# Slots handed out batch by batch with early scatters, and one folded projection in the second attention

## The diff under test

Every expert gets a region of the row table of its own, wide enough for all tokens, so a slot no longer depends on how many tokens the other experts receive. Choosing and numbering happen in four batches of 16 tiles, woven between the groups on VectorE; a running count (`taken`) is carried from batch to batch, and TensorE forms the ranks of a batch by 17 small matmuls. The table is no longer zeroed; instead 18 (first layer) or 16 (second) further indirect scatters write rows of zeros behind each region's end. The expert loop reads the row at which its tile begins from a table that `finish` computes. ScalarE writes normalised rows straight into `xn` where they went through a buffer and a DMA, and SyncE issues the group loads where GpSimd did. Two of four buffers of the first attention are zeroed by VectorE in the routing and two by VectorE at the start of the attention; GpSimd zeroed all four. In the second layer GpSimd issues 48 of its scatters during the routing. The second attention forms `keyed = (Wk^T Wq)^T x` with a weight that is multiplied out once, and scores `x` against it: one projection in place of two.

```diff
-ROWS = FT * (NT0 + 1)
+REGION = TOKENS + FT
...
+        nc.vector.tensor_tensor(self.spare_of_lane[:], const[:, C_TB:C_TB + n].unsqueeze(2).to_broadcast([P, n, FT // P]),
+                                const[:, C_LANE:C_LANE + FT // P].unsqueeze(1).to_broadcast([P, n, FT // P]), ALU.add)
+        nc.vector.tensor_scalar(jump, self.padded[:], -1.0, float(REGION), ALU.mult, ALU.add)
...
+        chained(nc.vector.tensor_tensor(passed[:, :, 0:E - 1], passed[:, :, 0:E - 1],
+                                        jump[:, 0:E - 1].unsqueeze(1).to_broadcast([P, n, E - 1]), ALU.mult))
+        chained(nc.vector.reduce_sum(row, passed[:, :, 0:E - 1], AX.X))
+        chained(nc.vector.tensor_tensor(row, row, const[:, C_TB:C_TB + n], ALU.add))
+        chained(nc.vector.tensor_scalar(to_spare, row, -1.0, float(E * REGION), ALU.mult, ALU.add))
+        chained(nc.vector.tensor_tensor(to_spare, to_spare, passed[:, :, E - 1], ALU.mult))
+        chained(nc.vector.tensor_tensor(row, row, to_spare, ALU.add))
+        nc.vector.tensor_copy(self.row_of_tile[:], row[0:1, :])
+        chained(nc.vector.scalar_tensor_tensor(self.slot_of_lane[:], row.unsqueeze(2).to_broadcast([P, n, FT // P]), float(tag),
+                                               const[:, C_LANE:C_LANE + FT // P].unsqueeze(1).to_broadcast([P, n, FT // P]),
+                                               ALU.add, ALU.add))
...
+            def keep_logits(g, i):
+                dve.wait_ge(logit_ready, g + 1)
+                nc.vector.tensor_copy(logits[:, size * g:size * (g + 1), :], logit_ps[i][:]).then_inc(logit_read, 1)
+            def choose(b, i):
+                tiles = slice(many * b, many * (b + 1))
+                wide = lambda a: a.unsqueeze(2).to_broadcast([P, many, E])
+                rev = const[:, C_REV:C_REV + E].unsqueeze(1).to_broadcast([P, many, E])
+                dve.wait_ge(logit_read, 2 * b + 2)
+                for top, hot in ((top1, kept1[i]), (top2, kept2[i])):
+                    these = logits[:, tiles, :] if hot is kept1[i] else base[:]
+                    chained(nc.vector.reduce_max(top[:, tiles], these, AX.X))
+                    chained(nc.vector.tensor_tensor(score[:], these, wide(top[:, tiles]), ALU.is_ge))
+                    chained(nc.vector.tensor_tensor(score[:], score[:], rev, ALU.mult))
+                    chained(nc.vector.reduce_max(first[:], score[:], AX.X))
+                    chained(nc.vector.tensor_tensor(hot[:], score[:], wide(first[:]), ALU.is_equal))
+                    if hot is kept1[i]:
+                        chained(nc.vector.scalar_tensor_tensor(base[:], hot[:], -3.0e38, logits[:, tiles, :], ALU.mult, ALU.add))
+                nc.vector.tensor_tensor(hits[i][:], kept1[i][:], kept2[i][:], ALU.add).then_inc(hits_ready, 1)
+            def number(b, i):
+                tiles = slice(many * b, many * (b + 1))
+                dve.wait_ge(counts_ready, b + 1)
+                chained(nc.vector.tensor_tensor(base[:], rank_ps[i][:, 0:many, :],
+                                                taken[:, 0:E].unsqueeze(1).to_broadcast([P, many, E]), ALU.add))
+                chained(nc.vector.tensor_tensor(taken[:, 0:E], taken[:, 0:E], rank_ps[i][:, many, :], ALU.add))
+                for k, hot in enumerate((kept1[i], kept2[i])):
+                    chained(nc.vector.tensor_tensor(score[:], base[:], hot[:], ALU.mult))
+                    chained(nc.vector.reduce_sum(first[:], score[:], AX.X))
+                    nc.vector.tensor_copy(routing.slot[k][:, tiles], first[:])
+                    nc.vector.tensor_scalar(xn[:, tiles, F_SLOT + k], first[:], float(tag), None, ALU.add)
+                    last = nc.vector.tensor_scalar(xn[:, tiles, F_SHIFT + k], const[:, C_TOK + many * b:C_TOK + many * (b + 1)],
+                                                   float(k), None, ALU.add)
+                    if k == 0:
+                        chained(last)
+                last.then_inc(slots_ready, 1)
+                dve.wait_ge(slots_ready, b + 1)
+            for member, semaphore in zero_first:
+                nc.vector.memset(member[:].bitcast(F32), 0.0).then_inc(semaphore, 1)
+            for t in range(groups + 4):
+                if live(t): take_group(t, t % 2)
+                if live(t - 1): inverse_root(t - 1, (t - 1) % 2)
+                if live(t): moments(t, t % 2)
+                if t == 3:
+                    if const_loaded is not None:
+                        dve.wait_ge(*const_loaded)
+                    chained(nc.vector.tensor_copy(taken[:], const[:, C_RUN:C_RUN + E + 1]))
+                if live(t - 5) and t % 2: number((t - 5) // 2, (t - 5) // 2 % 2)
+                if live(t - 3): keep_logits(t - 3, (t - 3) % 2)
+                if live(t - 3) and t % 2 == 0: choose((t - 4) // 2, (t - 4) // 2 % 2)
+            chained(nc.vector.tensor_tensor(padded[:], taken[:, 0:E], const[:, C_RUN:C_RUN + E], ALU.subtract))
...
+            nc.vector.tensor_tensor_scan(ends[:], const[:, C_ONE:C_ONE + E], padded[:], 0.0, ALU.mult, ALU.add)
+            chained(nc.vector.tensor_tensor(routing.pad_slot[:], taken[:].unsqueeze(2).to_broadcast([P, E + 1, FT // P]),
+                                            const[:, C_LANE:C_LANE + FT // P].unsqueeze(1).to_broadcast([P, E + 1, FT // P]), ALU.add))
...
+            def load_group(g, i):
+                if results is None:
...
+                    wait(sp, added, g - 1)
...
+                sp.dma_start(dst, src).then_inc(group_in[g], 16)
+            def keep_turned(g, i):
+                sp.wait_ge(xnT_ready, g + 1)
+                sp.dma_start(xnT[:, size * P * g:size * P * (g + 1)], xnT_now[i][:]).then_inc(xnT_kept[i], 16)
+            for g in range(2):
+                load_group(g, g)
+            for t in range(2, groups + 2):
+                if live(t): load_group(t, t % 2)
+                keep_turned(t - 2, t % 2)
...
-                wait(act, turned_ready, g - 1)
-                wait(act, xn_kept[i], 16 * turn)
                 for t in range(size):
-                    last = nc.scalar.activation(xn_now[i][:, t:t + 1, :], x[:, bass.ds(size * g + t, 1), :], ACT.Identity,
+                    last = nc.scalar.activation(xn[:, size * g + t, 0:D], x[:, size * g + t, :], ACT.Identity,
                                                 bias=shift[i][:, t:t + 1], scale=rstd[i][:, t:t + 1])
                 last.then_inc(xn_ready, 1)
...
+                pe.wait_ge(hits_ready, b + 1)
+                wait(pe, slots_ready, b - 1)
+                for t in range(many):
+                    n = many + 1 - t
+                    nc.tensor.matmul(rank_ps[i][:, t:, :], const_bf[:, C_ONE:C_ONE + P], hits[i][:, t, :].unsqueeze(1).to_broadcast([P, n, E]),
+                                     start=(t == 0), stop=False, skip_group_check=True)
+                nc.tensor.matmul(rank_ps[i][:, 0:many, :], const_bf[:, C_TRI:C_TRI + P], hits[i][:], start=False, stop=True,
+                                 skip_group_check=True).then_inc(counts_ready, 1)
...
+                r = sp.value_load(routing.row_of_tile[0:1, bass.ds(i, 1)], min_val=0, max_val=rows_in.shape[0] - FT)
+                sp.dma_start(tok[j][:], rows_in[bass.ds(r, FT), :].rearrange("(s p) d -> p s d", p=P)).then_inc(tile_in[j], 16)
...
+                mine, spare = (a[:, bass.ds(S * i, S)] for a in (slot_of_lane, spare_of_lane))
+                nc.vector.tensor_tensor(away[:], tok[j][:, :, F_SHIFT:F_SHIFT + TOP], spare.unsqueeze(2).to_broadcast([P, S, TOP]),
+                                        ALU.subtract).then_inc(target_step, 1)
...
     def scatter(pool, first, end):
-        if first == 0 and rows_zeroed is not None:
-            pool.wait_ge(*rows_zeroed)
         for n in range(first, end):
             t, k = divmod(n, TOP)
-            at = bass.IndirectOffsetOnAxis(ap=routing.slot[k][:, t:t + 1], axis=0)
-            nc.gpsimd.indirect_dma_start(rows, at, xn[:, t, :], None).then_inc(scattered, 16)
+            row, slot = (xn[:, t, :], routing.slot[k][:, t:t + 1]) if t < TILES else (zero[:], pad_slot[:, n - TOP * TILES:n - TOP * TILES + 1])
+            at = bass.IndirectOffsetOnAxis(ap=slot, axis=0)
+            nc.gpsimd.indirect_dma_start(rows, at, row, None).then_inc(scattered, 16)
...
-        pool.wait_ge(scattered, 16 * TOP * TILES)
+        pool.wait_ge(scattered, 16 * (TOP * TILES + routing.pads))
...
+            sp.wait_ge(q_zeroed, 2)
...
-            routing.finish(nc, dve, const, False, oT[:].rearrange("p g q -> p (g q)"))
+            for member in members[2:4]:
+                nc.vector.memset(member[:].bitcast(F32), 0.0).then_inc(q_zeroed, 1)
+            routing.finish(nc, dve, const, False, TAGS[0], oT[:].rearrange("p g q -> p (g q)"))
...
+            everything = TOP * TILES + routing.pads
...
-                if live(t): scatter(pool, 4 * t, 4 * t + 1)
+                scatter(pool, min(4 * t, everything), min(4 * t + 1, everything))
...
```

(122 more changed lines are left out.)

181 lines of the change are left out of this document (61 added, 120 removed).

## The computation

```python
xn = layernorm(x)
x = x + causal_attention(xn) + moe0(xn)      # 16 heads of 8; 8 experts, top 2, GELU
xn = layernorm(x)
x = x + attention1(xn) + moe1(xn)            # one head of 128; 7 routed experts, top 2, SwiGLU, and a shared one

def attention1(x):
    q, k, v = x @ Wq.T, x @ Wk.T, x @ Wv.T   # 128 x 128 each
    return softmax(q * 128 ** -0.5 @ k.T) @ v

def moe(x):
    logits = x @ gate.T
    weight, chosen = top_2(logits)           # weights from a softmax
    return sum(weight[k] * expert[chosen[k]](x) for k in range(2))
```

## Baseline

| | |
|---|---|
| median of 3 runs | 1710.15 us (1708.83 to 1710.93) |
| profiled execution, its own time | 1708.15 us |
| profiled execution, span in the trace | 1706.5 us |
| TensorE matmul busy | 1444.2 us (85%) |
| VectorE busy | 1129.4 us (66%) |
| ScalarE busy | 790.1 us (46%) |
| GpSimd busy | 791.5 us (46%) |

### Profiler output for the unedited kernel

One profiled execution on the slowest core, in us unless ns is written; L12 is line 12 of the kernel. 1 busy time (PEld: TensorE's weight loads), 2 busy tenths in 40 slices (PEclk: granted clock), 3 DMA queues, 4 the chain that ended last, 5 costly groups with the idle time before them and its releaser, 6 DMA issues. The chain is left out here.

```text
span 1706.5 us, 36583 instructions
## 1 busy us (share of the span) xinstructions
PE 1444.2 (85%) x11476; PEld 1213.1 (71%) x11476; DVE 1129.4 (66%) x2983; ACT 790.1 (46%) x1631; POOL 791.5 (46%) x909
## 2 busy tenths in 40 slices
PE   2438999999999986999991649881999999996999
PEld 2424555555555556999991547770999999996999
DVE  6356667666766644677675954450888888874777
ACT  3403655666565654656561425550444444431222
POOL 5133666666666642555552017774344444442110
PEclk9999999999999997999996559995999999997999
DMA  6968767766777716888873722223766776632231
GB/s 173 233 175 209 183 180 185 183 177 176 189 179 180 183 47 203 250 251 250 249 216 124 226 81 85 84 80 101 234 211 217 216 222 212 214 130 94 84 87 57
DMA packets 195111, 291.49 MB, mean 171 GB/s; under 512 B 22832, under 2 KB 150320, under 8 KB 195024
## 3 DMA queue, kind: packets, MB, share of 16 engines
q1 hardware_dynamic: 169152, 223.36, 46.9%
q0 software_dynamic: 25872, 67.05, 12.8%
HBM read 193.43 MB, written 79.07 MB: 160 GB/s over the span
## 5 line engine op out<-in xcount | busy, mean ns | idle before, releaser
L773 POOL DMA_INDIRECT rows_out<-experts_y,experts_target x282 | 289.5, 1027 | 331.7 <-DVE experts_y L725 180.4
L1181 DVE TENSOR_REDUCE att_maxima<-att_bank_s 128x2 f32<-128x512 f32 (+1 forms) x384 | 257.5, 687 | 136.5 <-PE att_bank_s L927 136.5
L802 POOL DMA_INDIRECT rows_in<-xn,routing_slot x256 | 246.5, 963 | 114.8 <-issue 64.3
L594 PE MATMUL experts_y_ps<-experts_pack,experts_hT 128*128 128x128 f32 x2256 | 274.6, 275 | 0.0
L594 PEld LDWEIGHTS experts_y_ps<-experts_pack,experts_hT 128*128 128x128 f32 x2256 | 264.3, 192 | 0.0
L583 PE MATMUL experts_hid_ps<-experts_x_high,experts_w_high 128*128 128x256 f32 x844 | 251.5, 298 | 0.0
L583 PE MATMUL experts_hid_ps<-experts_x_low,experts_w_high 128*128 128x256 f32 x844 | 239.4, 284 | 0.0
L583 PE MATMUL experts_hid_ps<-experts_x_high,experts_w_low 128*128 128x256 f32 x844 | 239.4, 284 | 0.0
L1124 ACT ACTIVATE att_probs_a<-att_bank_t 128x512 f32<-128x512 f32 x256 | 152.5, 598 | 166.5 <-PE att_bank_t L956 166.5
L956 PE MATMUL att_bank_t<-member,att_k_dense 98*128 98x512 f32 x384 | 185.1, 484 | 2.6 <-DMA member<-att_max_rows 1.5
L923 PE MATMUL att_bank_s<-member,att_q_dense 96*128 96x512 f32 x384 | 172.0, 451 | 9.1 <-DMA member<-stacks 8.2
(11 more groups left out here) (173 smaller groups left out, 2871.9 us busy)
## 6 DMA issues: line engine op xcount, KB each, us to landing
experts_pack<-in_packs SPq DMA_DIRECT2D x70, 768.0 KB
experts_pack<-in_packs SPq DMA_DIRECT2D x71, 578.0 KB
member<-stacks SPq DMA_DIRECT2D x256, 96.0 KB
experts_tok<-rows_in SPq DMA_DIRECT2D x141, 132.0 KB
stacks<-att_parts SPq DMA_DIRECT2D x64, 256.0 KB
att_q_dense<-stacks SPq DMA_DIRECT2D x32, 384.0 KB
att_k_dense<-stacks SPq DMA_DIRECT2D x32, 384.0 KB
rows_in<-zero POOLq DMA_DIRECT2D x9, 1056.0 KB, 14.9
```

Source lines behind the costliest of these rows:

```text
L594: last = nc.tensor.matmul(y_ps[j % 2][:, s, :], hT[j % 2][:, c, s * P:(s + 1) * P], wp(j)[:, o + c * D:o + (c + 1) * D], start=(c == 0), s ...
L773: nc.gpsimd.indirect_dma_start(rows_out, at, y[j % NY][:, s, :], None).then_inc(y_out[j % NY], 16)
L802: nc.gpsimd.indirect_dma_start(rows, at, xn[:, t, :], None).then_inc(scattered, 16)
L1181: nc.vector.reduce_max(maxima[s % 2][:, t, members[0]:members[-1] + 1, g], bank_s[u % 3][:].rearrange("p (m k) -> p m k", m=len(members)), ...
```

## Expected

It took TensorE as over 90% busy in the unchanged expert loops and VectorE as the busy engine of the second routing. Gains summed as 21 - 3 + 21 = 39 us, hence 1671 us, range 1650 to 1692 us.

## Timing with the edit

New time over old: 1.0146, so slower.

The changed kernel took 1734.89 us (median of 3 runs, 1732.38 to 1737.28), the kernel before 1710.15 us. The ratio is 1.0146 with a 95% interval of 1.012 to 1.0171: slower by about 1.5%, where 1671 us had been forecast. Ratios leave out one run, of the fifth experiment, that took 2162.56 us at a mean TensorE clock of 0.66 of full speed, where all others had 0.93 to 0.95; the median given there counts it.

The account below looks back on a forecast made before the run.

Parts of the forecast that it names:

- a 21 us wait for the DMAs that zeroed the row table: First routing: ScalarE's 21.04 us wait for the copy of normalised rows, behind the zeroing DMAs, disappears.
- 34 us in all: First routing: total taken off, from the vanished wait and shorter choosing and numbering, less the longer groups.
- 12 us for the shorter tail: First routing: choosing and numbering from 93.89 to 115.05 us shrink to the last batch's, some 9 us.
- 8 us for the batches: First routing: three batches woven between the groups lengthen them by about 8 us.
- The first attention was to give back 12 to 13 us: First attention: about 8 us zeroing, 2 us more in `finish`, 2 to 3 us pad scatters; net gain 21 us with first routing.
- Zeroing two buffers on VectorE: Start of the first attention: VectorE zeroes two buffers before its first step, about 8 us.
- The scatters of rows of zeros at the end: End of the first attention: pad scatters cost 2 to 3 us.
- The second routing was to lose 3 us: Second routing: tail shrinks to about 9 us, but work moved between the groups costs 10 to 12; loss 3 us.
- The second attention was to gain 21 us: Second attention: 24 us off as 96 scatters remain, 122 us, within 139 us arithmetic; weight folding and `finish` cost 3 us.
- the folded projection brings little: Second attention: the missing projection brings little itself, since the dropped copy and matmul run beside the exponentials' chain; no size given.
- The expert loops were to keep their time: Expert loops, TensorE busy over 90%: they keep their work and were expected to keep their time.
- the strongest way to a slower kernel: 141 expert tiles slow by 0.3 us each, 42 us; with half the routing gain, about 1722 us; slower overall: chance 0.04.

Follow-up runs that it names:

- the fifth experiment: The changed kernel with group loads issued ahead of the stores, and two projections in the second attention as in the kernel before; 1693.39 us, ratio 0.9902 to the kernel before.

## Review

### Why the prediction was wrong

The main cause of the outcome, 1734.89 us against 1710.15 us, is the order in which SyncE issues DMAs in the two routings, the stages in which the tokens are normalised and assigned to experts. The change moved the loads of the token groups from GpSimd to SyncE and put each behind the store of an earlier group's turned rows. The store waits for ScalarE, which waits for VectorE, which waits for the load before; so a load, the statistics, the normalising and the copy follow each other, where they used to overlap. With every store moved two groups later in SyncE's stream, so that the loads run ahead of the stores, and nothing else changed, the kernel took 1691.22 us, 0.9927 of the kernel before (interval 0.9911 to 0.9944). With only the loads moved to SyncE, behind its stores, in the kernel before, it took 1790.65 us, 1.0504 of it; that kernel has two stores in front of a load, and loses more than the changed one. In the changed kernel the groups of the second routing came 16.4 us apart, with the loads ahead 8.0 us before the first batch and 10.6 to 11.9 us between batches.

The Trainium skill has both halves of this in "DMA: Bandwidth & Descriptors": in its section "Anatomy of one DMA — SWDGE (gpsimd) path", that a wait for a semaphore is made on the issuing sequencer, before dispatch, and not by the DMA engines; and in "Issuing engines are not separate DMA queues", that DMAs run on the same 16 engines whichever engine issues them. The traces agree: SyncE waited 106.3 us in the second routing for what its stores needed, while a load, once issued, landed in 5.8 us from SyncE and in 6.2 us from GpSimd.

Point by point:

- The first routing was to lose a 21 us wait for the DMAs that zeroed the row table, and 34 us in all. The wait went, but the stage shortened by 12.0 us only (115.1 to 103.1). This is the step that failed: the move of the loads to SyncE was seen in the diff and was given no cost. With the loads ahead of the stores the stage took 81.9 us, 33.2 us less than before, near the size forecast, but in part by luck. The terms named were 21 us for the wait and 12 us for the shorter tail, less 8 us for the batches, which make 25 and not 34. And one stretch that the change also shortened was in no term: in the kernel before a small VectorE operation lasted 12.55 us beside GpSimd's zeroing of the attention buffers, and ScalarE waited 14.07 us for what came behind it (rows in the last section).
- The first attention was to give back 12 to 13 us; it gave back 18.2. Zeroing two buffers on VectorE was put at 8 us and measured 8.5 (549.9 us to 541.4 when GpSimd did it during the routing, with the loads ahead in both). The scatters of rows of zeros at the end were put at 2 to 3 us and cost about 8: the next stage begins 12.1 us after the last addition (642.0 to 654.1), before 3.8 us (644.2 to 648.0). Four scatters take 4.8 us of the 12.1; in the other 7.1 no engine works, and what the exit waits for is open.
- The second routing was to lose 3 us; it lost 42.4. Of these 20.8 went when the loads were put ahead (146.4 to 125.6), and 20.1 more when 32 scatters in place of 48 were issued inside the stage (125.6 to 105.5). The two overlap, and the shares hold in this order only: by VectorE's last slots, which came 139.3 us into the stage and 104.7 us with the loads ahead, the order of issue alone costs 35 us, and the 48 scatters held the changed kernel's stage open for 7.1 us at most. What is left, 1.5 us, is what the batches cost beyond what the shorter tail gives, less than the 3 us forecast. That the early scatters would hold the block open was the second step missed: 48 of them, 1.26 us apart, only begin when the first batch has its slots.
- The second attention was to gain 21 us and gained 21.8, from 169.0 to 147.2. The mechanism was right: 128 scatters had held the stage open, and 96 fit inside its arithmetic. That the folded projection brings little was right as well: with two projections put back (loads ahead in both) the ratio was 0.9902 against 0.9927, with overlapping intervals, and the sequences stayed 4.1 us apart.
- The expert loops were to keep their time: 262.4 us after 262.8, and 525.3 after 522.7 (522.0 with the loads ahead). The additional row read and the additional VectorE operation per tile, which the strongest way to a slower kernel charged with 42 us, cost at most these 2.5 us. The kernel did end slower, but by another way.

The sum had priced the arithmetic that moved and not the waits that moved with it. With the loads ahead of the stores and 32 early scatters the kernel took 1678.76 us (0.9826 of before), 29 us less than the kernel before measured beside it (1707.67 us), where the sum had 39.

What stays open: in that last kernel the second attention, forecast at 147 us from the scatters left to it, took 155.0 us and ended 10.8 us after all its work, with no engine and no DMA busy in the trace.

### What to carry to other kernels

When a DMA moves from one issuing engine to another, read the new engine's stream in order and write down, for each issue, what the instruction in front of it waits for. A load for a later group belongs ahead of a store of an earlier one; behind it, the load waits for the whole pipeline between them, and the wait shows as idle time of the busiest engine with a DMA as its releaser. Work pulled early into a stage must also be done before that stage's own end, or it only moves the stage's end.

### What the runs showed of the hardware

While GpSimd fills a buffer, some VectorE operations stand still. In the kernel before (timeline of the first routing) an operation on 8 numbers per partition lasts 12.55 us beside four memsets of GpSimd. In the other fifteen groups of the two routings the same operation takes 0.17 us twelve times and at most 0.78:

```profile
25.04 13.87 POOL L1514 MEMSET member<- 128x4096 f32 x4
...
26.53 12.55 DVE L264 TENSOR_SCALAR route_newton<-route_newton 128x8 f32<-128x8 f32 x1
...
40.13 2.03 ACT L370 ACTIVATE route_xn_now<-x,route_shift,route_rstd 128x128 f32 x5 [14.07 <-DVE route_shift L266]
```

So the zeroing that the change took from GpSimd had held up the first routing twice, once by its own memsets and once by the DMAs. With the loads ahead of the stores and two of these buffers zeroed by GpSimd during the first routing, the same operation took 3.29 us beside the first memset, and that stage 85.2 us in place of 81.9.

The other way round the traces are not as plain. In the changed kernel's first attention three scatters beside VectorE's first memset took 1.03, 1.00 and 0.96 us, as elsewhere, and one beside the second took 4.70 us:

```profile
106.06 3.47 DVE L1245 MEMSET member<- 128x4096 f32 x1 [0.80 <-issue]
...
106.58 1.03 POOL L813 DMA_INDIRECT rows_in<-xn,routing_slot  x1
...
110.34 3.47 DVE L1245 MEMSET member<- 128x4096 f32 x1 [0.80 <-issue]
110.48 4.70 POOL L813 DMA_INDIRECT rows_in<-xn,routing_slot  x1 [0.30 <-issue]
```

With VectorE's two memsets out of this stage no scatter there took more than 1.52 us. So the long scatter goes with them, but what makes one of four wait is open.

The Trainium skill says in "GPSIMD Engine Reference", section "Key points", that the two engines share their SBUF interfaces and contend when a VectorE instruction runs in a 2-port mode or has two SBUF inputs. The lengthened VectorE operations have one tensor as input, so they would fall under the first half; whether they run in such a mode no row shows. The second half was neither borne out nor refuted: VectorE's products of two tensors took 0.17 us (at 14.48 and 18.00 us of the run in which GpSimd zeroed two buffers in the routing) beside GpSimd's memset, as without it. But a memset has no tensor as input, and beside a GpSimd operation that reads one these rows say nothing.
